# Routing tokens to their two experts on the chip, instead of running all eight experts on every token

**Profile.** How to read it: one execution, slowest core, us unless ns; L and a number is a source line. 1 busy time by engine, 2 the same in 40 slices (tenths; PEclk the granted TensorE clock), 3 DMA queues, 4 the chain that set the end, 5 groups by cost and what they waited for, 6 DMA issues and landing times.

```text
span 581.9 us, 11786 instructions
## 1 busy us (share of the span) xinstructions
PE 531.4 (91%) x3462; PEld 392.4 (67%) x3462; DVE 449.6 (77%) x1356; ACT 333.1 (57%) x647; POOL 211.0 (36%) x219
## 2 busy tenths in 40 slices
PE   1369999999999999999999999999999999999831
PEld 0137777777777777777777777777777777777711
DVE  1255778797989978797989888797989888787760
ACT  1295656575756666575756565575756566464440
POOL 2011416162442516262442525252442525251620
PEclk9879999999999999999999999999999999999975
DMA  3311000010110101010100101010100100010100
GB/s 92 111 36 38 16 2 1 3 39 16 30 28 22 33 16 37 4 37 15 35 19 22 32 17 36 4 37 14 35 19 23 32 20 19 5 32 3 36 18 19
DMA packets 28000, 15.32 MB, mean 26 GB/s; under 512 B 1465, under 2 KB 27458, under 8 KB 27970
## 3 DMA queue, kind: packets, MB, share of 16 engines
q1 hardware_dynamic: 27970, 14.96, 9.4%
HBM read 10.76 MB, written 4.19 MB: 26 GB/s over the span
## 4 chain that ended last, share of the span: by engine, by line
PE 88%; SPq 4%; issue 3%; ACT 2%; DVE 1%; DMA 1%; POOL 0%; POOLq 0%; DVEq 0%
PE y_ps L719 39%; PE h_ps L697 9%; PE h_ps L696 9%; PE h_ps L695 9%; PE state_ps L745 5%; PE state_ps L742 5%; PE misc_ps L802 2%; PE misc_ps L695 2%; PE misc_ps L696 2%; PE misc_ps L697 2%; SPq L204 2%; PE misc_ps L757 1%; PE misc_ps L795 1%; PE misc_ps L781 1%; SPq L190 1%
## 5 line engine op out<-in xcount | busy, mean ns | idle before, releaser
L719 PEld LDWEIGHTS y_ps<-w_raw,h_act 128*128 128x128 f32 x2048 | 248.4, 192 | 21.0 <-issue 3.0
L719 PE MATMUL y_ps<-w_raw,h_act 128*128 128x128 f32 x2048 | 249.4, 275 | 1.8 <-DVE acc L608 1.8
L323 ACT ACTIVATE h_act<-h_ps 128x512 f32<-128x512 f32 x256 | 144.5, 595 | 15.6 <-PE h_ps L697 9.4
L608 DVE SCALAR_TENSOR_TENSOR acc<-y_ps,mix,acc 128x128 f32<-128x128 f32 x448 | 125.1, 340 | 2.2 <-PE y_ps L719 2.0
L695 PE MATMUL h_ps<-xt_hi,w_hi 128*128 128x512 f16 x256 | 97.6, 381 | 0.0
L696 PE MATMUL h_ps<-xt_lo,w_hi 128*128 128x512 f16 x256 | 97.6, 381 | 0.0
L697 PE MATMUL h_ps<-xt_hi,w_lo 128*128 128x512 f16 x256 | 97.5, 381 | 0.0
L418 ACT ACTIVATE proj<-misc_ps 128x456 f32<-128x456 f32 x60 | 33.1, 551 | 70.0 <-PE misc_ps L697 68.8
L566 DVE TENSOR_REDUCE o<-qs 128x128 f32<-128x512 f32 x64 | 67.9, 1060 | 1.2
L257 POOL TENSOR_TENSOR kv<-k_dec,proj 128x512 f32<-128x512 f32 x64 | 67.6, 1077 | 1.3
L557 DVE TENSOR_TENSOR qs<-state_ps,q_dec 128x512 f32<-128x512 f32 x64 | 43.5, 680 | 23.9 <-PE state_ps L745 14.9
(11 more groups left out here) (106 smaller groups left out, 672.3 us busy)
## 6 DMA issues: line engine op xcount, KB each, us to landing
x_in<-in_L_attn_inputs_dram SPq DMA_DIRECT2D x16, 128.0 KB
x_res<-in_L_attn_inputs_dram SPq DMA_DIRECT2D x16, 128.0 KB
out_dram<-y_out SPq DMA_DIRECT2D x16, 128.0 KB
x_in<-in_L_attn_inputs_dram SPq DMA_DIRECT2D x16, 127.0 KB
x_res<-in_L_attn_inputs_dram SPq DMA_DIRECT2D x16, 127.0 KB
out_dram<-y_out SPq DMA_DIRECT2D x16, 127.0 KB
w_raw<-in_L_ffn_w_dram SPq DMA_DIRECT2D x1, 1024.0 KB, 5.8
x_in<-in_L_attn_inputs_dram SPq DMA_DIRECT2D x16, 1.0 KB
```

The lines of the kernel that those rows point to most:

```text
L323: act.activation(h_act[e % 4][f][:, :], h_ps[e % 2 * 2 + f][:, :], ACT.Gelu).then_inc(gelu_done, 1)
L608: i = dve.scalar_tensor_tensor(out=acc[bp][:, j, :], in0=y, scalar=w, in1=acc[bp][:, j, :], op0=ALU.mult, op1=ALU.add)
L719: i = pe.matmul(y_ps[e % 2][:, c], h_act[e % 4][f][:, c], w2_raw[:, e, f, :], start=(f == 0), stop=(f == FH - 1))
```

**Old kernel.**

| | before |
|---|---|
| time, median of 2 runs | 582.91 us (582.5 to 583.33) |
| the profiled execution's own time | 583.58 us |
| its span | 581.9 us |
| busy: PE / DVE / ACT / POOL | 531.4 / 449.6 / 333.1 / 211.0 us |
| moved by DMA | 15.32 MB |

**Reference program.**

```python
xn = layernorm(x)
q, k, v = heads(xn @ Wq, 4), heads(xn @ Wk / 2, 4), heads(xn @ Wv, 8)      # 16 heads
log_gate = log_sigmoid(heads(xn @ Wg1 @ Wg2, 4)) / 16
state = state * exp(log_gate_t) + outer(k_t, v_t);  o_t = q_t @ state      # over the 256 tokens of a sequence
s = (silu(xn @ Wg + bg) * headnorm(o)) @ Wo
vals, idx = top_k(xn @ router_w.T, 2);  weight = softmax(vals)
f = sum over the two experts e of weight_e * (gelu(xn @ w1[e]) @ w2[e])    # w1[e] 128x256, w2[e] 256x128
out = x + s * silu(f)
```

**Change tried.** First all 16 blocks are loaded, normalized, turned and given their router logits. Then DVE finds each token's pair of experts (28 pairs) and its place in a list ordered by pair in which every pair begins a new tile of 128 places; 91 tiles hold any outcome. GpSimd sends each token's row (normalized values as high and low f16, the two mixing weights, the token's number: 131 words) to its place in a table in device memory with one indirect DMA for each of the 64 token tiles; the table has first been filled with padding rows. The attention steps follow, 18 of them; from step 6 on, each has eight slot tiles between its parts. A slot tile is loaded from the table, turned, sent through its two experts (TensorE reads the two weight addresses into registers), mixed, passed through SiLU, and its rows sent back to token order by another indirect DMA of GpSimd. At the end the 16 blocks of results are loaded back, multiplied with the attention results, which have been kept on the chip, added to the input and stored. The diff, cut to its core (lines added, with unchanged ones around them; the lines removed are those of the stages above):

```diff
+PAIRS = [(a, c) for a in range(EXPERTS) for c in range(a + 1, EXPERTS)]
+NC = len(PAIRS)
+NT = 64
+SLOTS = (NT * P + NC * (P - 1)) // P
+PADROWS = SLOTS // 7
+WORDS = 131
+PA, PB, TOKEN = 128, 129, 130
+
+RING = 10
+FIRST_STEP = 6
...
+        def units(step, e, ahead):
+
+            u = 8 * (step - FIRST_STEP) + e + ahead
+            return u if 0 <= u < SLOTS else None
...
+            for b in range(1, blocks):
+                load_x(b)
...
+            sp.wait_ge(pad_made, 2)
+            n = PADROWS * P
+            for i in range(SLOTS * P // n):
+                sp.dma_start(slots[i * n:(i + 1) * n, :].rearrange("(p j) w -> p j w", p=P),
+                             pad[:, :, :]).then_inc(pad_stored, 16)
+
+            for b in range(blocks):
+                sp.wait_ge(sent[b], 16 * TILES)
+            for u in range(SLOTS):
+                wait(sp, mixed_out[u % RING], 16 * (u // RING))
+                sp.dma_start(slot[u % RING][:, :], slots[u * P:(u + 1) * P, :]).then_inc(slot_loaded[u % RING], 16)
+
+            for i in range(RING):
+                sp.wait_ge(mixed_out[i], 16 * ((SLOTS - i + RING - 1) // RING))
+
+            def load_back(b):
+                wait(sp, summed, b - 2)
+                for src, dst in pieces(gb, b, back[b % 3]):
+                    sp.dma_start(dst, src).then_inc(back_loaded[b % 3], 16)
+
+            def store(b):
+                sp.wait_ge(summed, b + 1)
+                for dst, src in pieces(ob, b, xs[:, TILES * b:TILES * b + TILES, :]):
+                    sp.dma_start(dst, src).then_inc(stored, 16)
+
+            for b in range(blocks + 2):
+                if b < blocks:
+                    load_back(b)
+                if b >= 2:
+                    store(b - 2)
+            sp.wait_ge(stored, 16 * PIECES * blocks)
...
+            def rstd_of(b):
+                wait(pool, ln_step, 3 * b + 3)
+                wait(pool, xn_done, b - 1)
+                pool.tensor_tensor(rstd[b % 2][:, :], var_eps[b % 2][:, :], minus_half[:, :],
+                                   ALU.pow).then_inc(rstd_done, 1)
...
+            pool.wait_ge(places_done, 2)
+            for t in range(NT):
+                pool.indirect_dma_start(slots[:, :], bass.IndirectOffsetOnAxis(place_u[:, t:t + 1], 0), row[:, t, :],
+                                        None).then_inc(sent[t // TILES], 16)
+
+            def send_back(u):
+                wait(pool, silu_done, u // 2 + 1)
+                pool.indirect_dma_start(mixed[:, :], bass.IndirectOffsetOnAxis(slot[u % RING][:, TOKEN:TOKEN + 1].bitcast(U32), 0),
+                                        silu[u // 2 % (RING // 2)][:, u % 2, :], None).then_inc(mixed_out[u % RING], 16)
+
+            for k in range(STEPS):
+                for e in range(8):
+                    u = units(k, e, -4)
+                    if u is not None:
+                        send_back(u)
+                    if 1 <= k <= blocks and e < 2:
...
+            def gelu(u):
+                wait(act, up_done, u + 1)
+                wait(act, down_done, u - 2)
+                act.activation(h_act[u % 3][:, :], h_ps[u % 2][:, :], ACT.Gelu).then_inc(gelu_done, 1)
+
+            def weigh_first(u):
+                wait(act, down_done, u + 1)
+                wait(act, mix_done, u - 1)
+                act.activation(ya[u % 2][:, :], y_ps[u % 2][:, 0:P], ACT.Copy,
+                               scale=slot[u % RING][:, PA:PA + 1]).then_inc(ya_done, 1)
+
+            def silu_tanh(v):
+                wait(act, mix_done, last_of_pair(v))
+                wait(act, silu_done, v - 1)
+                n = last_of_pair(v) - 2 * v
+                act.activation(mix_t[v % 2][:, 0:n, :], mix[v % 2][:, 0:n, :], ACT.Tanh, scale=0.5).then_inc(mix_t_done, 1)
...
+            def moments_of(b):
+                dve.wait_ge(x_loaded[b], 16 * PIECES)
                 for j in range(TILES):
...
+            def normal(b):
+                wait(dve, rstd_done, b + 1)
+                wait(dve, hi_done, b - 2)
+                wait(dve, lo_done, b - 2)
+                for j in range(TILES):
+                    i = dve.tensor_scalar(xn[b % 3][:, j, :], xs[:, TILES * b + j, :], moments[b % 2][:, j, 0:1],
+                                          rstd[b % 2][:, j:j + 1], ALU.subtract, ALU.mult)
+                i.then_inc(xn_done, 1)
+
+            def low(b):
+                wait(dve, hi_done, b + 1)
+                dve.tensor_tensor(row[:, TILES * b:TILES * b + TILES, P // 2:P].bitcast(F16), xn[b % 3][:, :, :],
+                                  row[:, TILES * b:TILES * b + TILES, 0:P // 2].bitcast(F16), ALU.subtract).then_inc(lo_done, 1)
...
+            def top_two():
+                dve.wait_ge(logits_done, blocks)
+                dve.tensor_copy(logit[:, :, :].rearrange("p t e -> p (t e)"), logit_ps[:, :]).then_inc(route, 1)
+                dve.wait_ge(tokens_made, 3)
+                dve.tensor_copy(row[:, :, TOKEN:TOKEN + 1].bitcast(I32).rearrange("p t a -> p (t a)"),
+                                token[:, :]).then_inc(places_done, 1)
+                r8 = rev[:, :].rearrange("p (a e) -> p a e", a=1).broadcast_to([P, NT, EXPERTS])
...
+            def places():
+
+                own = is_pair[:, :, :].rearrange("p (g i) c -> p g i c", i=8)
+                now = upto_now[:, :, :].rearrange("p (g i) c -> p g i c", i=8)
+                dve.tensor_copy(now[:, :, 0, :], own[:, :, 0, :]).then_inc(route, 1)
+                for i in range(1, 8):
+                    dve.wait_ge(route, 20 + i)
+                    dve.tensor_tensor(now[:, :, i, :], now[:, :, i - 1, :], own[:, :, i, :], ALU.add).then_inc(route, 1)
+                for g in range(8):
...
+            def keep_slot(u):
+                wait(dve, slot_turned, u + 1)
+                wait(dve, up_done, u - 2)
+                dve.tensor_copy(slot_t[u % 3][:, :], turn_ps[:, 0:2 * P]).then_inc(slot_t_done, 1)
+
+            def add_second(u):
+                v = u // 2
+                wait(dve, ya_done, u + 1)
+                wait(dve, silu_done, v - 1)
+                dve.scalar_tensor_tensor(out=mix[v % 2][:, u % 2, :], in0=y_ps[u % 2][:, P:2 * P],
+                                         scalar=slot[u % RING][:, PB:PB + 1], in1=ya[u % 2][:, :], op0=ALU.mult,
+                                         op1=ALU.add).then_inc(mix_done, 1)
+
+            def silu_of(v):
+                wait(dve, mix_t_done, v + 1)
+                n = last_of_pair(v) - 2 * v
+                for u in range(2 * v, 2 * v + n):
+                    wait(dve, mixed_out[u % RING], 16 * (u // RING))
+                dve.scalar_tensor_tensor(out=silu[v % (RING // 2)][:, 0:n, :], in0=mix_t[v % 2][:, 0:n, :], scalar=1.0,
+                                         in1=mix[v % 2][:, 0:n, :], op0=ALU.add, op1=ALU.mult).then_inc(silu_done, 1)
+
+            for i in range(blocks + 2):
+                if i < blocks:
+                    moments_of(i)
+                if i == 1:
+                    split_small()
+                if 1 <= i <= blocks:
+                    normal(i - 1)
+                if 2 <= i:
+                    low(i - 2)
+                if i == 15:
+                    negative_abs(0)
+            top_two()
+            places()
+
+            for k in range(max(STEPS, LAST_UNIT_STEP + 2)):
+                for e in range(8):
+                    if units(k, e, 2) is not None:
+                        keep_slot(units(k, e, 2))
+                    if units(k, e, -1) is not None:
...
+            for b in range(blocks):
+                tiles = slice(TILES * b, TILES * b + TILES)
+                dve.wait_ge(attn_done, b + 1)
+                dve.wait_ge(back_loaded[b % 3], 16 * PIECES * (b // 3 + 1))
+                dve.tensor_tensor(back[b % 3][:, :, :], back[b % 3][:, :, :], row[:, tiles, 0:P],
+                                  ALU.mult).then_inc(gated_back, 1)
+                dve.wait_ge(gated_back, b + 1)
+                dve.tensor_tensor(xs[:, tiles, :], xs[:, tiles, :], back[b % 3][:, :, :], ALU.add).then_inc(summed, 1)
...
+            def turn_slot(u):
+                wait(pe, slot_loaded[u % RING], 16 * (u // RING + 1))
+                wait(pe, slot_t_done, u)
+                for c in range(2):
+                    i = pe.transpose(turn_ps[:, c * P:(c + 1) * P], slot[u % RING][:, c * P // 2:(c + 1) * P // 2].bitcast(F16),
+                                     ident16[:, :])
+                i.then_inc(slot_turned, 1)
+
+            experts = {}
+
+            def read_experts(u):
+                experts[u] = [pe.value_load(expert_at[0:1, i * P + u:i * P + u + 1], min_val=0, max_val=P * (EXPERTS - 1))
+                              for i in range(2)]
+
+            def up(u):
+                wait(pe, slot_t_done, u + 1)
+                wait(pe, gelu_done, u - 1)
+                xh, xl = slot_t[u % 3][:, 0:P], slot_t[u % 3][:, P:2 * P]
+                for i in range(2):
```

(167 more changed lines are left out.)

775 lines of the change are left out of this document (355 added, 420 removed).

**Effect.** Change in run time: +56.2%.

The kernel takes 910.51 us with the change (910.16 to 910.86, two runs), against 582.91 us before: 1.562 times the time, with a 95% interval of 1.5553 to 1.5687. The profiled execution took 910.16 us, its span is 908.4 us. The forecast had the direction and not the size: 690 us, between 580 and 790.

The account below looks back on a forecast made before the run. TensorE was taken as the bound before, busy 140 of 140 us in mid-run. Afterwards phases in a row, 82 + 35 + 75 + 96 + 336 + 73, sum to 697 us; predicted 690 us, between 580 and 790.

Parts of the forecast that it names:

- A busy TensorE before, and fewer expert matmuls after: TensorE, busy 140 of 140 us, was the bound; expert matmuls fall from 384 to some 137 us, so 247 us leave.
- Phases in a row instead of side by side: Whole kernel: the change takes apart a full pipeline and puts phases in a row, together 697 us.
- load and normalize: Start: normalizing and turning 16 blocks ahead of everything, about 4.5 us of VectorE each, 82 us with the start.
- routing: After normalizing: some fifty dependent VectorE operations, half of them of the 680 ns kind or larger, 35 us.
- 64 scatters: After routing: 64 scatters in order on GpSimd, whose smallest arithmetic takes 1016 ns, 75 us.
- six steps without experts: Six attention steps, each a loop through reads and key sums, then ScalarE, GpSimd and TensorE: 16 us each, 96.
- full steps: Twelve steps at 28 us, 336: VectorE loses expert additions, normalization and router, gains slot tiles; handoffs and register loads unpriced.
- results back and out: End of the kernel: 8.4 MB come back and go out at 115 GB/s, 73 us.
- 8.4 MB at the end at the 115 GB/s seen in loading: End of the kernel: results come back and go out at the rate seen in loading, 73 us.
- The hold-up by the scatters: Between routing and attention: attention is held up behind the 64 GpSimd scatters, 75 us.
- The strongest way to the other side: Whole kernel: scatters at half a GpSimd operation, 20 us steps, overlapped tail give 500 us; faster by over 2%: chance 0.13.

**Why the prediction had the direction right and the size wrong.**

**The main cause.** The change is slower because it puts work ahead of and behind the pipeline that used to run beside TensorE, and most of the loss is transfers. In 449 of the 908 us TensorE is busy for 37 us. The largest part is one piece of each block. A block is moved in three: 127 rows, 1 row and 128 rows. The 127 rows move at some 20 GB/s, where the 128 rows move at 111 to 120, and they hold up the start right behind them for 4.4 to 6.7 us, where other starts take 0.4. This now stands 48 times on the path (16 inputs, 16 results brought back, 16 outputs). With nothing altered but that the 127 rows were cut into 112 and 15, the changed kernel took 721.9 us instead of 910.5. The loss of 327.6 us so falls by 188.6, 58% of it. The same cut in the kernel before brought 14 us, at its two ends, for there the steps hide the other transfers.

**A busy TensorE before, and fewer expert matmuls after: right, but not that TensorE loses as much.** The forecast took from the chain of waits that the expert matmuls set the time before, with 384 us, and that 247 us of it would go. TensorE was busy for 442 us on the two tiles that the expert matmuls write, and for 202 after, 240 less. But TensorE's busy time fell only by 112 us, from 531 to 419: the state's matmuls grew from 66 to 109 us (a third one now adds the carried row, which GpSimd added before), and turning tokens and slot tiles takes 42 us in a tile of its own. The forecast had no term for that. TensorE's share of the chain fell from 88% to 36%.

**Phases in a row instead of side by side: right.** Normalizing, routing, scatter, steps without experts, full steps and end stand one behind the other in the trace, in the order of the sum. The terms, forecast and measured (us):

| term | forecast | measured | with 127 rows cut |
|---|---|---|---|
| load and normalize | 82 | 108 | 62 |
| routing | 35 | 41 | 41 |
| 64 scatters | 75 | 82 | 82 |
| six steps without experts | 96 | 117 | 126 |
| full steps | 336 | 342 | 342 |
| results back and out | 73 | 218 | 69 |
| sum | 697 | 908 | 722 |

The last column comes near the forecast in part by luck: loading and normalizing was put 20 us too high (4.5 us of VectorE a block, where with fast transfers a block follows the other every 3.1 us) and the six steps 30 us too low.

**The step that failed: 8.4 MB at the end at the 115 GB/s seen in loading, 73 us.** The end took 218 us, and this one term holds 145 us of the total error of 211. With the 127 rows cut it took 69 us. The same pieces also set the pace of the first term: 108 us, against 62 once they were cut. The 115 GB/s were the mean of the first 25 us before, which were mostly weights; the blocks themselves were not looked at alone. The price could be seen before the change: of the three starts of the first block one lasted 4.77 us, where the median is 0.43, and the starts of input blocks held 3% of the chain.

```profile
L190 SPq DMA_DIRECT2D x_in<-in_L_attn_inputs_dram x3: 343/429/4765, 0.8 to 6.0; - x3
```

The Trainium skill, in "DMA: Bandwidth & Descriptors", the section on why a DMA increments its semaphore by 16, says that a transfer takes the largest number of engines up to 16 that divides the slowest dimension (here the rows) on both of its sides, and names 127 partitions as a case for one. The trace agrees: in the kernel after, some 20 GB/s for 127 rows with the DMA engines' mean busy share at 0.07, about one engine's worth of sixteen, 111 to 120 GB/s for 128 rows, and 121 on average for the whole end with 112 and 15 rows. Why the start behind the 127 rows is held until they have nearly moved was not tested.

**The hold-up by the scatters: right.** The forecast had 75 us in which attention waits for them, and 82 were measured: 64 of about 1.27 us. With the scatters issued between the parts of the first five attention steps the kernel took 859.2 us, 51.4 less. So nearly two thirds of that stretch were program order on GpSimd and the rest came back as longer steps. With both repairs it took 667.1 us, still 14% over the kernel before. The 84 us that remain are phases in a row: 173 us in which the steps don't run, against about 60 before, and steps that took 493 us together against 520.

**The six steps without experts: too short by a fifth.** They recur every 20.6 us, where 16 were forecast. The loop of reads, sums, exponentials and products was named, but the recorded clock of TensorE in them was 0.81 on average, with spells at 0.50, that is at 1.2 GHz. The clock does set the time here: with the 127 rows cut, a step that ran at 0.50 throughout took 27.0 us. No step ran at 2.4 GHz throughout, so how much of the 4.6 us is the clock's stays open.

**The full steps: the number nearly right, the reason not, and here most of the gain was lost.** The forecast took VectorE's work, some 17 us a step by its own count, and raised it to 28 for handoffs and register loads, twelve times. What came was eleven steps of 31 us, against 33 before. VectorE was busy for 16.2 us of such a step, as counted, but TensorE for 28.1: it is still the busiest engine. A step has half the pairs of token tile and expert, 16 instead of 32, and they cost TensorE 17.0 us instead of 27.2, 1.06 us a pair instead of 0.85; that this comes from matmuls of 128 columns in place of 512 is likely, but was not tested. The state's third matmul and the turning added 4.3 us. Register loads and register addresses, which the forecast left unpriced, are a small part: with fixed addresses the kernel took 896.3 us, 14.2 less, 1.2 us a step. What the fewer matmuls are worth without the phases was measured in the kernel before with five of eight experts cut to a remnant, and no routing: 497.2 us, 86 less, with VectorE then the busiest at 118 of 140 us. Against such a gain stand the phases around the steps: with fast transfers the changed kernel still took 721.9 us. The 3 us of a step in which TensorE waits were not taken apart beyond the 1.2 of the registers.

**The strongest way to the other side** was a 500 us run with cheap scatters, steps of 20 us and a tail of 45. The scatters took 1.27 us, the steps 31 and the tail 218; none of the three held.

**What to carry to other kernels.**

A transfer that is hidden has no price in the time, and gets one when a change puts it on the path: before moving it there, look at the rate of that very transfer and at the longest start among it and what stands right behind it, not at a mean rate over a stretch that moved something else. When a change removes work of the engine that binds, first find what that is worth by cutting the work down in place; in that pipeline 240 us of matmuls were worth 86, and what the phases put around the steps cost has to be set against such a number. A queue that runs in program order holds up whatever stands behind a long loop, so the loop is better laid between the steps that don't need it.

**What the runs showed of the hardware that I had not expected.**

The 127-row transfer moves some 20 GB/s beside 111 to 120 for a 128-row one of the same packets, and 112 + 15 rows bring it to 121 GB/s on average with the other pieces. Its own start takes 0.24 to 0.39 us; what takes 4.4 to 6.7 us is the start right behind it, here that of a single row. A scatter of 128 rows of 524 bytes by GpSimd took 0.96 us and came every 1.27 us, 53 GB/s.

Where the trace holds no record of TensorE's clock, the matmuls tell it. In the kernel after, the column says 1.00 through the scatter, in which TensorE had 4.3 us of work in 82. But the first two state matmuls behind it took 2.07 us together, and the next two of the same form, 4.5 us later, 1.12:

```profile
231.96 2.07 PE L862 MATMUL state_ps<-kv,tri 128*128 128x512 f32 x2 [77.69 <-POOL kv L263]
...
236.45 1.12 PE L862 MATMUL state_ps<-kv,tri 128*128 128x512 f32 x2
```

So TensorE came back from the scatter at half rate, 1.2 GHz. It did so with the 127-row transfers cut too, where the same two matmuls took 2.08 us and the column says 0.50. There the clock stayed at 0.50 for some 40 us more, and the six steps took 126 us instead of 117.
